# Five places for the scan states and their decays, and the expert routing cut into smaller pieces at other steps

### Which function is being tuned?

```python
def step(h, ins):                       # 256 channels x 16 states, 1024 steps, two directions
    dA_t, dBu_t, C_t = ins
    h = dA_t * h + dBu_t
    return h, einsum('bdn,bn->bd', h, C_t)
y = (ys + u * D) * silu(z)
x1 = layernorm(x + (x + out_fwd + out_bwd))
...
gate_logits = x1 @ Wg + bg
top_vals, top_idx = top_k(gate_logits, 2)
combine = sum(one_hot(top_idx, 8) * softmax(top_vals))
h = einsum('td,edh->eth', x1, W0) + b0
g = silu(einsum('td,edh->eth', x1, W1) + b1)
y = einsum('eth,ehd->etd', h * g, W2) + b2
out = layernorm(x1 + einsum('te,etd->td', combine, y))
```

### Which lines change?

The ring of states and that of the first half's decays get five places instead of four. To make room, the routing's transposed x is put into the buffer of the gathered rows, and a small buffer for biases into that of x1; two waits guard the shared place. The logits move from step 11 to 12; the choice of the best two, before one piece at step 12, becomes one at 14 and one at 15; the ratio of the weights moves to 18, the ranks from 13 to 17; the arithmetic on the slots, before one piece with the ranks, is split over 17 and 19; the shares move from 13 to 21. The 16 scatters stand at steps 20 to 30 instead of 16 to 30, the gathers at 41 to 51 instead of 41 to 56. One weighing, one mixing and three steps of the norms move by one or two steps.

```diff
--- before.py
+++ after.py
@@ -40,6 +40,8 @@
 XR = BC + R
 DIRS = ("f_", "b_")
 ROWS = 5
+STATES = 5
+DECAYS = 5
 W_RING = 4
 BANKS = 3
 TURNED = tuple(range(3, N, 2))
@@ -52,14 +54,15 @@
 B_TURN, DTU_TURN = 9, 15
 EARLY_U = 14
 NEXT_TURN = {29: 0, 30: 1, 45: 2, 46: 3}
-ROUTE = {12: ("best", 0), 13: ("comb", 0)}
-ROUTE_TILES = {10: [("x1T", 0), ("x1T", 1)], 11: [("logits", 0)], 13: [("rank", 0)]}
-WEIGH = {46: 0, 50: 1, 54: 2, 58: 3}
-MIX = {51: 0, 58: 1}
+ROUTE = {14: ("best", 0), 15: ("best", 1), 19: ("slots", 0), 21: ("comb", 0)}
+RATIO = 18
+ROUTE_TILES = {10: [("x1T", 0), ("x1T", 1)], 12: [("logits", 0)], 17: [("rank", 0)]}
+WEIGH = {46: 0, 50: 1, 52: 2, 58: 3}
+MIX = {51: 0, 59: 1}
 NORMS = {
     6: [("stats", -1, 1)], 7: [("spread", -1, "mid")], 8: [("root", -1, "mid"), ("newton", -1, "mid")], 9: [("apply", -1, 1)],
-    59: [("stats", 2, 0), ("stats", -2, 2)], 60: [("spread", 0, "ends")], 61: [("root", 0, "ends")],
-    62: [("newton", 0, "ends")], 63: [("apply", -2, 2)], 2: [("apply", 1, 0)],
+    60: [("stats", 2, 0), ("stats", -2, 2)], 61: [("spread", 0, "ends")], 62: [("root", 0, "ends"), ("newton", 0, "ends")],
+    63: [("apply", -2, 2)], 2: [("apply", 1, 0)],
 }
 
 
@@ -72,8 +75,8 @@
     return table
 
 
-SCATTER = spread_out(16, 17, 18, 18, 20, 20, 22, 22, 24, 24, 26, 26, 28, 28, 30, 30)
-GATHER = spread_out(41, 42, 42, 44, 44, 46, 46, 48, 50, 50, 52, 52, 54, 54, 56, 56)
+SCATTER = spread_out(20, 20, 21, 22, 22, 23, 24, 24, 25, 26, 26, 27, 28, 28, 29, 30)
+GATHER = spread_out(41, 42, 42, 43, 44, 44, 45, 46, 46, 47, 48, 48, 49, 50, 50, 51)
 SP_EVENTS = {1: ("store", -3), 12: ("res_load", 0), 52: ("xn_load", 2)}
 UNIT_STARTS = (36, 41, 47, 52, 57, 63, 68, 73, 79, 84, 89, 95)
 AROUND = (32,) + UNIT_STARTS + (100,)
@@ -164,8 +167,8 @@
     events = [("row_load", *at(k + 3))]
     if local == N - 1:
         events.append(("uc0", *following))
-    if ROUTE.get(k - 1, ("",))[0] == "best":
-        decays.insert(1, ("ratio", -1))
+    if k == RATIO:
+        decays.append(("ratio", -1))
     decays[1:1] = [e for e in NORMS.get(k, []) if e[0] == "root"]
     if (k + 2) % N in TURNED:
         decays[1:1] = [("decay1", *at(k + 2)), ("turned_drive", *at(k + 2))]
@@ -284,6 +287,16 @@
 def tile_before(q, i):
 
     return (q, i - 2) if i > 1 else (q - 1, TILES - 1 - i)
+
+
+def state_of(q, k):
+
+    return (q * STEPS + k) % STATES
+
+
+def decay_of(q, k):
+
+    return (q * STEPS + k) % DECAYS
 
 
 def tile_weights():
@@ -374,14 +387,14 @@
         pre = sb("pre", [P, NH, CH])
         dtu1 = sb("dtu1", [P, 2, CH])
         du = sb("du", [P, NH, CH])
-        decay0 = sb("decay0", [P, 4, CH])
+        decay0 = sb("decay0", [P, DECAYS, CH])
         rows_bc = sb("rows_bc", [P, ROWS, 2, CH])
         drive1 = sb("drive1", [P, 2, CH])
         turned_decay = sb("turned_decay", [P, 2, CH])
         dtu_turned = sb("dtu_turned", [P, 2, CB, P])
         b_turned = sb("b_turned", [P, 2, CB, N])
         drive_turned = sb("drive_turned", [P, 2, CB, P])
-        state = sb("state", [P, 4, NH, CH])
+        state = sb("state", [P, STATES, NH, CH])
         last = sb("last", [P, N, NH])
         y_turn = pre
 
@@ -414,7 +427,7 @@
         w1 = sb("w1", [P, W_RING, HID])
         w2 = sb("w2", [P, RING, HB, D])
         bias = sb("bias", [ROWS3, RING, BIAS], BF16)
-        raw = sb("raw", [E * HB, BIAS])
+        raw = x1[0:E * HB, 0, 0:BIAS // P, :].rearrange("p i d -> p (i d)")
         cut = sb("cut", [E * HB, 3, BIAS], BF16)
         xs = sb("xs", [P, RING, D])
         xsT = sb("xsT", [P, 2, 2, P])
@@ -422,7 +435,7 @@
         hg = sb("hg", [P, 2, HB * P])
         ys = sb("ys", [P, 2, 2, D])
         y_back = sb("y_back", [P, 2 * BLK, D])
-        x1T = sb("x1T", [P, L])
+        x1T = y_back[:, 0:BLK, :].rearrange("p i d -> p (i d)")
 
         drive0 = psum("drive0", [P, CH])
         dtu0 = psum("dtu0", [P, CH])
@@ -660,7 +673,7 @@
                 pe.wait_ge(product_ready, q * STEPS + k + 1)
                 for i in range(CB):
                     for h in range(NH):
-                        mm = pe.matmul(y_acc[:, i, h * P:(h + 1) * P], state[:, k % 4, h, i * P:(i + 1) * P],
+                        mm = pe.matmul(y_acc[:, i, h * P:(h + 1) * P], state[:, state_of(q, k), h, i * P:(i + 1) * P],
                                        ident[:], start=False, stop=(n == N - 1), is_transpose=True,
                                        skip_group_check=True)
                 mm.then_inc(summed, 1)
@@ -836,8 +849,8 @@
                 s, n = divmod(k, N)
                 if n == 0:
                     act.wait_ge(dt_ready, q * NSEG + s + 1)
-                wait(act, scan_ready, NH * (q * STEPS + k - 4) + 1)
-                act.activation(decay0[:, k % 4, :], dt[:, s % 2, 0, :], ACT.Exp,
+                wait(act, scan_ready, NH * (q * STEPS + k - DECAYS) + 1)
+                act.activation(decay0[:, decay_of(q, k), :], dt[:, s % 2, 0, :], ACT.Exp,
                                scale=a_neg[:, s // NC, 0, n:n + 1]).then_inc(decay0_ready, 1)
 
             def odd_decay(q, k):
@@ -984,6 +997,10 @@
                     act.activation(dtu_turned[:, s % 2], bank.rearrange("p (j d) -> p j d", j=CB),
                                    ACT.Copy).then_inc(left, 1)
                 elif name == "x1T":
+                    if q == 0:
+                        act.wait_ge(zeroed, 16 * 2)
+                    elif q > 1:
+                        act.wait_ge(scratch_ready, TILE_AT["mix", q - 2, 1] + 1)
                     act.activation(x1T[:, i * CH:(i + 1) * CH], bank, ACT.Copy).then_inc(left, 1)
                 elif name == "logits":
                     act.activation(logits[:], bank[:, 0:BLK * E].rearrange("p (i e) -> p i e", i=BLK),
@@ -1175,6 +1192,8 @@
                 if j == 0:
                     for i in range(2):
                         pool.wait_ge(y_stored[i], 16 * (UNITS // 2) * (q + 1))
+                    if q + 1 < B:
+                        pool.wait_ge(scratch_ready, TILE_AT["logits", q + 1, 0] + 1)
                 at = j % 2 * BLK + j // 2
                 pool.indirect_dma_start(y_back[:, at, :], None, y_sorted[q % 2],
                                         bass.IndirectOffsetOnAxis(ap=slots[:, q % 2, at:at + 1], axis=0)).then_inc(gathered[j // 2], 16)
@@ -1263,13 +1282,13 @@
 
                 s, n = divmod(k, N)
                 if h == 0:
-                    wait(dve, summed, q * STEPS + k - 3)
+                    wait(dve, summed, q * STEPS + k - STATES + 1)
                     if s % NC:
                         dve.wait_ge(last_ready, last_count(q, k - N))
                 if h == 0:
                     dve.wait_ge(drive0_ready, q * STEPS + k + 1)
                     dve.wait_ge(decay0_ready, q * STEPS + k + 1)
-                    decay, drive = decay0[:, k % 4, :], drive0[:]
+                    decay, drive = decay0[:, decay_of(q, k), :], drive0[:]
                 elif n in PLAIN:
                     nth = plain_no(q, k)
                     dve.wait_ge(drive1_ready, nth + 1)
@@ -1345,11 +1364,14 @@
                 dve.scalar_tensor_tensor(place[:], begins[:].rearrange("p (o e) -> p o e", o=1).to_broadcast([P, BLK, E]),
                                          float(P), bank[:, 0:BLK * E].rearrange("p (i e) -> p i e", i=BLK),
                                          ALU.mult, ALU.add).then_inc(scratch_free[nth % BANKS], 1)
+
+            def tiles_of(b, q):
+
+                bank_wait(dve, TILE_NO[b, ("rank", -1, 0, 0)])
                 link(dve.tensor_tensor(passed[:], tile_no[:].rearrange("p (i o) -> p i o", o=1).to_broadcast([P, TILES, E]),
                                        ends[:].rearrange("p (o e) -> p o e", o=1).to_broadcast([P, TILES, E]), ALU.is_ge))
                 link(dve.tensor_reduce(expert_f[:], passed[:], AX_X, ALU.add))
                 dve.tensor_scalar(expert[:, q % 2, :], expert_f[:], float(E - 1), None, ALU.min)
-                bank_wait(dve, nth)
                 dve.tensor_tensor(first[:], first[:], place[:], ALU.mult)
                 link(dve.tensor_tensor(second[:], second[:], place[:], ALU.mult))
                 dve.tensor_reduce(slots_f[:, 0, :], first[:], AX_X, ALU.add)
@@ -1365,11 +1387,13 @@
                 link(dve.tensor_reduce(vmax[:], mask[:], AX_X, ALU.max))
                 link(dve.tensor_tensor(mask[:], mask[:], spread_over(vmax), ALU.is_equal))
 
-            def best_two(b):
+            def best_one(b):
                 left_wait(dve, b, ("logits", -1, 0, 0))
                 link(dve.tensor_tensor(logits[:], logits[:], bg[:].rearrange("p (o e) -> p o e", o=1)
                                           .to_broadcast([P, BLK, E]), ALU.add))
                 first_best(b, logits, m1, first)
+
+            def best_two(b):
                 link(dve.scalar_tensor_tensor(work[:], first[:], NEG, logits[:], ALU.mult, ALU.add))
                 first_best(b, work, m2, second)
```

(12 more changed lines are left out.)

### What did one profiled run look like?

One profiled execution on the slowest core, in us unless ns is written; L12 is line 12 of the kernel. 1 busy time (PEld: TensorE's weight loads), 2 busy tenths in 40 slices (PEclk: granted clock), 3 DMA queues, 4 the chain that ended last, 5 costly groups with the idle time before them and its releaser, 6 DMA issues. The chain is left out here.

```text
span 2542.3 us, 41619 instructions
## 1 busy us (share of the span) xinstructions
PE 2121.4 (83%) x12906; PEld 1573.5 (62%) x12906; DVE 1882.2 (74%) x2557; ACT 1944.0 (76%) x3638; POOL 1971.4 (78%) x1394
## 2 busy tenths in 40 slices
PE   6787767988889888888888888888888898888994
PEld 3555545666666666666666566666666676667762
DVE  3999987887877787776877788777777778785211
ACT  6888866887887878888787978878788887776342
POOL 4999988777988779886889769887798878894312
PEclk8898788998999989998999989999899989999996
DMA  5444435665566656566566655665566666665762
GB/s 174 165 159 162 152 119 192 206 211 174 190 222 201 191 194 207 182 215 181 190 205 210 195 184 185 220 212 179 188 209 201 209 197 195 201 203 170 217 198 67
DMA packets 325644, 478.42 MB, mean 188 GB/s; under 512 B 32024, under 2 KB 207408, under 8 KB 325424
## 3 DMA queue, kind: packets, MB, share of 16 engines
q1 hardware_dynamic: 317232, 458.97, 56.7%
q0 software_dynamic: 8192, 16.79, 2.1%
HBM read 445.82 MB, written 29.83 MB: 187 GB/s over the span
## 5 line engine op out<-in xcount | busy, mean ns | idle before, releaser
L1102 POOL TENSOR_TENSOR state<-state,rows_bc 128x1024 f32<-128x1024 f32 x512 | 1204.5, 2360 | 122.0 <-DVE last L1291 107.2
L663 PE MATMUL y_acc<-ident,state 128*128 128x128 f32 x4096 | 572.2, 286 | 125.2 <-POOL state L1102 124.7
L663 PEld LDWEIGHTS y_acc<-ident,state 128*128 128x128 f32 x4096 | 489.9, 148 | 179.7 <-POOL state L1102 152.9
L1283 DVE TENSOR_TENSOR_SCAN state<-decay,last,drive 128x512 f32<-128x512 f32 x400 | 501.5, 1274 | 108.0 <-ACT decay L852 52.6
L1283 DVE TENSOR_TENSOR_SCAN state<-decay,drive 128x512 f32<-128x512 f32 x400 | 477.7, 1215 | 90.1 <-ACT decay L852 74.0
L1091 POOL TENSOR_TENSOR drive<-dtu,rows_bc 128x512 f32<-128x512 f32 x288 | 367.8, 1277 | 74.8 <-DMA rows_bc<-bc_rows 70.4
L805 PE MATMUL scratch<-xsT,w 128*128 128x128 f32 x2704 | 403.1, 293 | 0.0
L805 PEld LDWEIGHTS scratch<-xsT,w 128*128 128x128 f32 x2704 | 337.6, 196 | 88.5 <-issue 88.5
L840 ACT ACTIVATE decay<-dt,a_neg 128x512 f32<-128x512 f32 x512 | 361.4, 713 | 20.3 <-POOL dt L1109 19.2
L1260 DVE TENSOR_TENSOR drive<-dtu,rows_bc 128x512 f32<-128x512 f32 x512 | 348.9, 681 | 3.2 <-DMA rows_bc<-bc_rows 0.3
L696 PE MATMUL scratch<-xnT,in_u 128*128 128x512 f32 x512 | 270.4, 677 | 58.5 <-DVE place L1345 32.6
(11 more groups left out here) (153 smaller groups left out, 2981.8 us busy)
## 6 DMA issues: line engine op xcount, KB each, us to landing
rows_bc<-bc_rows SPq DMA_DIRECT2D x512, 512.0 KB, 4.4
w<-in_W SPq DMA_DIRECT2D x522, 256.0 KB
xs<-x_sorted SPq DMA_DIRECT2D x184, 64.0 KB, 3.9
y_sorted<-ys SPq DMA_DIRECT2D x88, 128.0 KB, 3.9
rows_bc<-in_W SPq DMA_DIRECT2D x30, 256.0 KB
xn<-in_x SPq DMA_DIRECT2D x8, 512.0 KB, 7.7
res<-in_x SPq DMA_DIRECT2D x8, 512.0 KB, 6.3
out<-x SPq DMA_DIRECT2D x8, 512.0 KB, 5.2
```

The lines of the kernel that those rows point to most:

```text
L663: mm = pe.matmul(y_acc[:, i, h * P:(h + 1) * P], state[:, k % 4, h, i * P:(i + 1) * P], ident[:], start=False, stop=(n == N - 1), is_trans ...
L1102: pool.tensor_tensor(state[:, k % 4], state[:, k % 4], rows_bc[:, row(q, k), 1:2, :].to_broadcast([P, NH, CH]), ALU.mult).then_inc(product ...
L1283: dve.tensor_tensor_scan(state[:, k % 4, h, :], decay, drive, last[:, n, h:h + 1] if s % NC else 0.0, ALU.mult, ALU.add).then_inc(scan_rea ...
```

### How fast was the old version?

| | |
|---|---|
| time | 2549.82 us, median of 3 (2549.61 to 2551.94) |
| the profiled execution's own time, its span | 2544.19 us, 2542.3 us |
| busy: TensorE, ScalarE, GpSimd, VectorE | 83%, 76%, 78%, 74% |
| multiply by C on GpSimd | 512 x 2360 ns, 1204.5 us |
| scans on VectorE | 800 x 1215 to 1274 ns, and 224 from transposed drives |
| indirect scatters, gathers on GpSimd | 128 x 989 ns, 128 x 964 ns |
| granted TensorE clock, mean | 0.921 of full speed |

### What was predicted before the run?

No single engine was taken to set the pace: scans' engine, multiplications by C and adding matmuls run in one chained order. 2549.8 - 35 (routing) + 10 (denser transfers) = about 2525 us, range 2498 to 2552.

### Faster or slower?

New time over old: 1.0287, so slower.

The changed kernel takes 2621.36 us (median of 4 runs, 2619.51 to 2623.99), the kernel before beside it 2549.72 us. The ratio is 1.0287, 95% interval 1.0264 to 1.0311: slower by about 72 us, where 25 us faster was forecast.

A forecast was written before the change was run, and what follows sets the result against it.

The forecast's parts named there:

- 1.5 us a round: Scatters and gathers in 11 steps instead of 15 or 16: denser slots make GpSimd the limit, costing about 10 us.
- 5 us a round recovered: Routing stretch of each round: later selection and smaller pieces win back waiting, 35 us over seven rounds with scans.
- 13.3 us of GpSimd's idle time: Routing stretch of one round: GpSimd idle 8.18 us, then 5.16 us behind slot arithmetic; ScalarE's softplus chain owns a part.
- pieces of 1.7 us: Routing bundles on VectorE, cut into pieces of about 1.7 us that neighbouring steps can absorb.
- The fifth places: Rings of states and decays: state place buys next to nothing (6.7 us wait over 33 times); decays' wait not large.
- The strongest way to the other side: Routing in steps without VectorE slack, denser transfers: both compactions cost 4 us a round, no wait returns; about 2570 us; slower 0.14.

### Why was the prediction wrong?

**The outcome and its main cause.** The kernel became 2.9% slower (2549.7 to 2621.4 us), and mainly because the indirect scatters and gathers were packed into fewer steps. They left steps in which they had cost little and entered steps in which GpSimd, the engine that issues them, was already the limit. Moved alone, the scatters cost 1.0% (1.0102, 1.0071 to 1.0133) and the gathers 1.2% (1.0116, 1.0083 to 1.0149). Together that is 2.2 of the 2.9 points, and the changed kernel with only the routing put back stood at 1.0227, the same 2.2 to 2.3. The routing's new places account for the rest, 0.6 points (1.0287 against 1.0227, intervals 1.0264 to 1.0311 and 1.0185 to 1.0269, which overlap a little). The same difference shows with the gathers at their old places: 1.0165 with the new routing, 1.0102 without it.

**Two terms failed.** The prediction added up a gain of 35 us from the routing and a cost of 10 us from the packing. The packing measured 26 us for the scatters and 30 us for the gathers, each moved alone, and the routing's new places cost 17 us (2604.5 us with the routing put back, 2621.4 us with it moved). That makes 73 us, against the 72 us measured for the whole change. The gain was off by some 52 us and the cost by 46.

**The first: "1.5 us a round" for the packing.** The prediction had the price of a denser step right: 1.0 us for a transfer plus 0.16 to 0.3 us before it, so two in place of one make a step 1.2 us longer, and near 5 us a step where they are dense. Four more scatters in steps 20 to 28 made them 4.9 us longer, five more gathers in steps 40 to 48 made those 5.9 us longer. What failed was the other side. It assumed that the emptied steps fall back to what the other engines need, and that this is much less. In steps 16 to 20 it is exactly as much: 18.0 us with five scatters, 17.9 us with two, because VectorE waits 2.2 us for TensorE's last sum of the segment, TensorE being in a projection of 3.6 us and an expert's matmuls, and so the scans that follow come late, and GpSimd waits for them. After the gathers, GpSimd ran ahead and then stood for the loads of rows, 4.85 and 3.71 us at a time; of 5.9 us lost in steps 40 to 48, 1.9 us came back in steps 48 to 60. The profile held the warning: at the gate in the kernel before VectorE stands idle for 2.81 us behind TensorE, in the very steps that the scatters left, while GpSimd shows no gap but the 0.16 to 0.3 us before a transfer.

**The second: "5 us a round recovered" from the routing.** It was estimated from 13.3 us of GpSimd's idle time around the routing. The wait for the logits, 34.7 us in total, did vanish, but GpSimd's idle time did not follow: in steps 12 to 16 it was 13.2 us a round before and 12.7 us in the changed kernel (means of rounds 3 to 7). These steps took 28.8 us with the routing moved and 29.2 us with it put back, so 0.4 us a round came of it, and steps 16 to 20 became 2.4 us longer (20.2 against 17.8 us). The prediction took the length of the small operations (0.22 us) along to the new places and counted on pieces of 1.7 us; the two pieces of the selection took 5.1 to 5.2 us and 3.7 us in the rounds 2 to 7. The nine traces hold 200 small VectorE operations with two inputs in SBUF that started while GpSimd was at arithmetic, and none of them ended before that GpSimd operation did. Before, the best two were chosen while GpSimd waited, so nothing held them. In the new places GpSimd multiplies, and the medians went from 0.22 to 2.28 us (mask times priority), from 0.22 to 2.10 us (the second comparison), from 0.17 to 2.06 us (the running sum of tiles). VectorE was busy 57 us longer with the same instructions; with the routing put back that was 1887.6 us again, 5 us over the kernel before. Ten added products of two SBUF tiles a round in the kernel before cost 2.0%, ten reductions of one tile 0.3%: that something small stands between the scans is not what costs. The Trainium skill has the rule in "SBUF — State Buffer", section "Who interferes with whom": a VectorE instruction with two SBUF inputs contends with a GpSimd instruction that reads SBUF, and `tensor_reduce` never contends on trn2. The trace agrees, with up to 5014 ns for the products and 206 to 221 ns for the reductions.

**How the routing's 17 us come about.** The long operations added 52 us of busy time (1939.5 against 1887.6 us), of which most was absorbed; how much the vanished wait for the logits paid for was not taken apart. Beside them stands a second cause that the prediction did not count: the arithmetic on the slots moved right in front of the first scatter, which waits 1.93 us for it in each of seven rounds, 13.5 us in all, and did not wait with the routing put back. About 1.2 us of each of these waits is again a long operation (the 1.55 us for the tiles passed, 0.34 us before the change). How much of this wait reached the time was not tried. The last round, which has no scans, shows another part: from the start of the last multiplication to the end it is 234.5 us instead of 226.5 us in the kernel before, and 228.3 us with the routing put back.

**What was right, and what was near.** The fifth places buy nothing, and the shared buffers cost nothing: with the storage alone the ratio is 0.9997 (0.9978 to 1.0016). The strongest way to the other side was named: routing in steps without slack, and both packings at 4 us a round. Its sum does not come out: 4 us a round for the two together, over seven rounds, gives 2578 us and not 2570, and 4 us for each gives 2606 us. Measured were 3.7 us a round for the scatters and 4.3 us for the gathers, so it was 4 us for each. And it took the moved routing for a gain lost, where it was a cost.

**What stays open.** The pieces of the routing with less than two SBUF inputs at the new places were not tried, nor was the arithmetic on the slots one step earlier, so whether drawing the routing apart could gain is not known. TensorE's clock was not separated from the rest. Its mean grant was 0.911 to 0.912 in the changed kernel, 0.907 to 0.915 with the scatters alone, 0.910 to 0.914 with the gathers alone and 0.904 to 0.909 with the routing put back, against 0.912 to 0.924 in 42 executions of the kernel before. Among these 42, a grant lower by 0.010 went with a time about 14 us longer. By that estimate some 6 us of the 72 go with the lower clock, and at an equal clock the scatters cost 18, the gathers 19 and the routing 23 us, with 5 us left over: the packing is still the larger part, but by less. Whether the denser transfers bring the clock down, or the longer run does, no run here shows.

### What carries over to other kernels?

Work that is moved from one stretch of steps to another is charged in the new one at the limit there, and credited in the old one only if its engine was the limit there. Look in the old stretch for a wait of another engine that would end no sooner without the work: VectorE's wait at the gate here was 2.8 us, and moving four scatters away from around it shortened nothing that shows. Before moving small VectorE operations, see what GpSimd does at the new place: with two inputs in SBUF, operations of 0.17 and 0.22 us lasted until GpSimd's running one ended, 2.06 to 2.28 us in the median at three places here, so such operations were cheapest where GpSimd was idle. And when a chain of operations is moved, see what needs its result next: here the first transfer came to stand right behind it and waited 1.93 us in each of seven rounds (what a step between them would give was not tried).

### What did the runs show of the hardware that was not expected?

A single small product can be held by two GpSimd operations in a row, both of which started after it: the longest of the added ones ran from 348.53 to 353.54 us, and GpSimd's two multiplications beside it from 348.80 to 353.46 us. GpSimd's indirect transfers did not hold the products: the 49 that met nothing else of GpSimd's took 0.3 us or less. An operation with a single SBUF input can be held as well: the scalar add 1 + ratio on 128x8 had a median of 2.27 us already in the kernel before and 3.06 us in the changed kernel, and in this stretch of the timeline (all engines) it started while an indirect scatter was being issued and ended with the multiplication behind it.

```profile
1273.61 1.01 POOL L1187 DMA_INDIRECT x_sorted<-x,slots  x1 [0.16 <-DVE state L1302]
...
1273.99 3.06 DVE L1405 TENSOR_SCALAR wsum<-ratio 128x8 f32<-128x8 f32 x1
1274.65 2.36 POOL L1119 TENSOR_TENSOR state<-state,rows_bc 128x1024 f32<-128x1024 f32 x1
1277.08 0.20 DVE L1406 RECIPROCAL weight<-wsum 128x8 f32<-128x8 f32 x1
```

1273.99 + 3.06 = 1277.05, the multiplication ends at 1277.01. The reciprocal of the same size took 0.20 us in every round. The large products and scans of VectorE with one of their two full-size operands in PSUM kept their lengths (681 ns for 128x512 before and after) though they run beside GpSimd all the time.
